# A decoder layer with a mixture of experts: tokens sorted onto pages per batch, and five full pages taken through the experts right behind the last logits

**Profile.** One profiled execution on the slowest core, in us unless ns is written; L12 is line 12 of the kernel. 1 busy time (PEld: TensorE's weight loads), 2 busy tenths in 40 slices (PEclk: granted clock), 3 DMA queues, 4 the chain that ended last, 5 costly groups with the idle time before them and its releaser, 6 DMA issues.

```text
span 430.8 us, 7968 instructions
## 1 busy us (share of the span) xinstructions
PE 379.1 (88%) x2708; PEld 275.2 (64%) x2709; DVE 240.7 (56%) x609; ACT 147.9 (34%) x179; POOL 153.2 (36%) x231
## 2 busy tenths in 40 slices
PE   6999869999989999899999889805899999999970
PEld 6755548666567656686656587804577777777760
DVE  3472337855467854577653477497225565555561
ACT  2335621445443345414445301070323323233220
POOL 2052211123241132341122650063405666666652
PEclk9899999999999999999999899955569999999995
DMA  8940000000050000120000490010101111110000
GB/s 261 375 170 2 2 31 20 1 2 2 2 195 0 0 0 0 49 97 0 0 0 0 135 344 17 2 49 12 50 2 30 50 45 42 41 56 27 23 20 0
DMA packets 19139, 23.18 MB, mean 54 GB/s; under 512 B 1912, under 2 KB 16022, under 8 KB 19120
## 3 DMA queue, kind: packets, MB, share of 16 engines
q1 hardware_dynamic: 14800, 16.61, 11.5%
q0 software_dynamic: 2208, 4.21, 3.2%
q10 hardware_dynamic: 2112, 2.11, 1.4%
HBM read 19.58 MB, written 5.12 MB: 57 GB/s over the span
## 4 chain that ended last, share of the span: by engine, by line
PE 62%; DVE 17%; issue 6%; ACT 6%; POOL 5%; DMA 2%; ACTq 0%; DVEq 0%; POOLq 0%
PE bank L631 10%; PE s_banks L702 8%; PE bank L717 8%; PE s_banks L951 7%; PE bank L974 7%; PE bank L772 4%; ACT at_space L486 4%; PE bank L962 3%; PE s_banks L747 2%; PE s_banks L956 2%; POOL at_space L349 2%; PE bank L616 2%; DMA tok<-x_rows,take 2%; POOL out L441 1%; DVE mx L1159 1%
## 5 line engine op out<-in xcount | busy, mean ns | idle before, releaser
L486 ACT ACTIVATE at_space<-s_banks 128x2048 f32<-128x2048 f32 x40 | 75.2, 1879 | 90.9 <-PE s_banks L702 90.9
L349 POOL TENSOR_SCALAR_AFFINE_SELECT at_space<-at_space 128x512 f32<-128x512 f32 (+1 forms) x56 | 38.4, 700 | 121.7 <-ACT at_space L486 121.7
L702 PE MATMUL s_banks<-qk_space 32*128 32x128 f32 (+3 forms) x512 | 45.8, 460 | 1.7 <-ACT at_space L486 1.2
L717 PE MATMUL bank<-at_space,batch_space 128*32 128x128 f32 (+3 forms) x512 | 39.5, 451 | 4.1 <-POOL at_space L349 3.8
L717 PEld LDWEIGHTS bank<-at_space,batch_space 128*32 128x32 f32 x512 | 15.4, 112 | 30.4 <-issue 18.2
L702 PEld LDWEIGHTS s_banks<-qk_space 32*128 32x128 f32 x512 | 22.4, 184 | 14.6 <-issue 5.9
L441 POOL DMA_INDIRECT out<-tok,put x23 | 24.0, 1042 | 18.9 <-POOL put L426 18.9
L1101 DVE COPY batch_space<-bank 128x512 f32<-128x512 f32 x16 | 11.1, 691 | 32.8 <-PE bank L717 32.8
L360 POOL TENSOR_TENSOR rstd<-ve,half 128x2 f32<-128x2 f32 x16 | 11.3, 707 | 46.7 <-DVE ve L1123 46.6
L550 ACT ACTIVATE tok<-s_banks 128x512 f32<-128x512 f32 x23 | 13.8, 600 | 38.9 <-PE s_banks L956 38.9
L616 PE MATMUL bank<-ident 128*128 128x128 f32 x170 | 25.2, 308 | 1.6 <-POOL ident L323 1.6
(11 more groups left out here) (209 smaller groups left out, 859.6 us busy)
## 6 DMA issues: line engine op xcount, KB each, us to landing
w_lo<-in_L_ffn_W SPq DMA_DIRECT2D x1, 4096.0 KB, 16.9
at_space<-in_L_ffn_W SPq DMA_DIRECT2D x1, 4096.0 KB, 15.7
x_rows<-xr ACTq DMA_DIRECT2D x4, 514.0 KB, 3.3
tok<-in_x SPq DMA_DIRECT2D x4, 512.0 KB, 4.5
tok<-in_ctx SPq DMA_DIRECT2D x4, 512.0 KB, 4.6
xr<-in_x SPq DMA_DIRECT2D x4, 512.0 KB, 3.5
out<-tok,put POOLq DMA_INDIRECT x23, 2.5
at_space<-in_L_attn_Wq SPq DMA_DIRECT2D x1, 256.0 KB, 2.9
```

Of the source, the lines that this page charges most:

```text
L349: ins = nc.gpsimd.affine_select(out=diag, in_=diag, compare_op=ALU.is_ge, fill=zero, base=0, pattern=[[0, diag.shape[1]], [1, P]], channel ...
L486: nc.scalar.activation(at[:, unit % 5 * STRIPS:(unit % 5 + 1) * STRIPS, :], s_space[:], ACT.Square, scale=float(F) ** -0.5).then_inc(s_tak ...
L702: last = nc.tensor.matmul(s_bank[a][:, col:col + L - j * P], k_all[rows, chunk, j * P:(j + 1) * P], q_of[parity][rows, chunk, j * P:L], st ...
L717: last = nc.tensor.matmul(av_bank[32 * a:32 * a + 32, j * P:L], v_ext[:, j, head_of(hg, a), :], at[:, unit * STRIPS + a, col:col + L - j * ...
```

**Starting point.**

- time, median of three: 428.56 us (427.27 to 431.17)
- the profiled execution: its time, its span: 432.58 us, 430.8 us
- granted TensorE clock, mean: 0.935
- TensorE busy: 379.1 us, 88%
- VectorE busy: 240.7 us, 56%
- ScalarE busy: 147.9 us, 34%
- GpSimd busy: 153.2 us, 36%
- DMA moved: 23.18 MB

**Task.**

```python
def layer(x, ctx):                       # x, ctx: (4 batches, 512 tokens, 256), f32
    # 16 heads of 16: causal attention with squared scores, normalised by their sum, then Wo
    x = layernorm(x + attn(x, Wq, Wk, Wv, Wo))
    # one head of 256, causal softmax
    x = layernorm(x + xattn(x, ctx, ctx, WK, WV, WQ))
    t = x.reshape(-1, 256)               # 2048 tokens
    logits = (t @ w_red) @ normalised_rows(wg).T     # 8 experts
    gates = softmax(logits)
    idx, score = argmax(gates), max(gates)           # one expert for each token
    h = gelu(t @ W1[idx] + b1[idx])      # 256 -> 512
    o = (h @ W2[idx] + b2[idx]) * score  # 512 -> 256
    return layernorm(t + o)
```

**Patch.**

- The table of rows in DRAM has 23 x 128 slots and is in the order of pages: 128 slots that belong to one expert. It is filled in the setup with rows that lie outside the output. Each round ranks its 512 tokens among those placed before (`rank`, `slots`), gives out new pages, and GpSimd stores the rows to their slots with four indirect DMAs. A row carries its token's number.
- In the last stage, pages that the first three batches have filled are found and listed first (`full_pages`, `order_pages`, `first_lists`); at least five must be full. SyncE fetches these five with plain DMAs, and their first products stand right behind the last logits; the other experts are listed after the last batch is placed.
- SyncE fetches all pages; the indirect gathers on GpSimd are gone. The index of the output rows is copied from the fetched rows by VectorE.
- The biases are split in the setup and go over DRAM; W2 is loaded in four parts, and its high and low halves are done within the last stage, the low ones all on VectorE. Logits in a round come before the last half of the attention.

```diff
-    SORTED = TILES + E - 1
-    ROW = C + 1
+    ROW = C + 2
+    EARLY = -(-(ROUNDS * L - E * (P - 1)) // P)          # 5
 # SyncE
+            sp.dma_start(x2_rows.rearrange("(t p) c -> p t c", p=P),
+                         xr[:, 0:1, :].to_broadcast([P, SORTED, ROW])).then_inc(filled, 16)
...
+            def fetch(i, c):
+                if not (isinstance(i, int) and i * XG + c < XG):
+                    sp.wait_ge(o_ready, i * XG + c + 1 - XG)
+                row = sp.value_load(row_of[0:1, part(i * XG + c, 1)], min_val=0, max_val=(SORTED - 1) * P)
+                sp.dma_start(xg[c % XG], x2_rows[bass.ds(row, P), :]).then_inc(fetched[c % XG], 16)
+
+            sp.wait_ge(ordered, 1)
+            sp.wait_ge(rows_stored, 16 * TT * ROUNDS)
+            for c in range(EARLY):
+                fetch(0, c)
...
+            sp.wait_ge(rows_stored, 16 * TILES)
+            for c in range(EARLY, XG):
+                fetch(0, c)
 # GpSimd
+            def sorted_rows(b):
+                ready = fixed(pool, waited, b * 2 + 2)
+                for t in range(TT):
...
+                    nc.gpsimd.indirect_dma_start(
+                        out=x2_rows, out_offset=bass.IndirectOffsetOnAxis(ap=slot_i[:, t:t + 1].bitcast(U32), axis=0),
+                        in_=xr[:, t, :], in_offset=None,
+                        bounds_check=last_slot, oob_is_err=False).then_inc(rows_stored, 16)
...
                 for n in range(2):
                     low_half(i, n)
-
+                sorted_rows(i)
+                rows_free(i)             # waits until the four have landed
+
+            power(2 * ROUNDS)
             for e in range(2 * ROUNDS, E):
                 low_half(0, e)
-            power(2 * ROUNDS)
             power(2 * ROUNDS + 1)
-            for e in range(W2_POOL):
-                pool.wait_ge(w2_rounded, e + 1)
-                nc.gpsimd.tensor_tensor(w2_lo[:, e], ...)
+            sorted_rows(ROUNDS)
 # ScalarE
-                act.wait_ge(row_ready, b + 1)
-                act.dma_start(x2_rows.rearrange("(t p) c -> p t c", p=P)[:, part(b, TT), :], xr[:]).then_inc(rows_stored, 16)
...
             s = s_jobs(ROUNDS)
+            for e in range(3):
+                high_half_2(e)
             softmax(ROUNDS)
-            gates(ROUNDS)
-            act.wait_ge(w2_loaded, 16)
-            for e in range(E):
-                nc.scalar.activation(w2_hi[:, e], w2_lo[:, e].bitcast(F32), ACT.Copy).then_inc(w2_rounded, 1)
+            for e in range(3, E):
+                high_half_2(e)
 # TensorE
+            def rank(b, bank):
+                pe.wait_ge(hot_ready, b + 1)
+                ranks = bank[:, TT * E:(2 * TT + 1) * E].rearrange("p (t e) -> p t e", e=E)
+                nc.tensor.matmul(ranks, ones[:], placed_before[:].unsqueeze(1).to_broadcast([P, TT + 1, E]), start=True, stop=False)
+                for t in range(TT):
+                    nc.tensor.matmul(ranks[:, t + 1:], ones[:], onehot[:, t:t + 1, :].to_broadcast([P, TT - t, E]),
+                                     start=False, stop=False)
+                nc.tensor.matmul(ranks[:, 0:TT], earlier[:], onehot[:], start=False, stop=True).then_inc(ranked, 1)
...
             last_key = keys(ROUNDS, 1)
-            keep_clock(4)
+            pe.wait_ge(full_ready, 1)
+            full_before()
+            keep_clock(3)
             exps = cross_scores(last_key, [2, 3])
             done = probs_T(exps, 0)
             keep_clock(5)
             cross_out(0, done)
+            pe.wait_ge(full_ready, 2)
+            bank, job = g_slot()
+            list_by(bank, 0, page_col[:, 0:1])
+            list_by(bank, 32, page_e[:, 0:1]).then_inc(g_full, 1)
             done = probs_T(exps, 1)
             keep_clock(8)
             cross_out(1, done)
             rows_T(ROUNDS, 0)
-            keep_clock(14)
+            keep_clock(4)
+            s_free()
+            tile_T(0, 0)
+            keep_clock(6)
             rows_done = rows_T(ROUNDS, 1)
-            keep_clock(4)
-            logits(rows_done)
-            pe.wait_ge(hot_ready, B)
-            nc.tensor.matmul(banks[0][:, 0:TILES * E]..., earlier[:], hot, start=True, stop=True)
-            nc.tensor.matmul(banks[1][:, 0:TILES * E]..., ones[:], hot, start=True, stop=True).then_inc(counted, 1)
-            pe.wait_ge(place_ready, 1)
-            for t in range(TILES):
-                last = nc.tensor.matmul(banks[2][:, 0:2 * SORTED], lo_hot[:, t, :], place[:, t, :], ...)
-            pe.wait_ge(bias_stacked, 64)
-            keep_clock(10)
-            rows_T(0, 0)
-            keep_clock(3)
-            rows_T(0, 1)
+            tile_T(0, 1)
+            keep_clock(2)
+            bank = logits(rows_done)
             pe.wait_ge(w1_halved, E)
+            pe.wait_ge(ones_ready, 1)
+            pe.wait_ge(ordered, 1)
+            pe.wait_ge(b1_back, 16)
             known = {}
             up(0, 0, known, (1,))
+            rank(ROUNDS, bank)
             up(0, 1, known, (2,))
-            rows_T(0, 2)
+            tile_T(0, 2)
+            pe.wait_ge(experts_known, 1)
+            list_by(av_bank, 0, page_e[:, 0:1]).then_inc(listed, 1)
+            pe.wait_ge(g_empty, g.value(g.at))
+            pe.wait_ge(b2_back, 16)
             pe.wait_ge(w2_halved, E)
             step(0, 0, known, (3,))
+            pe.wait_ge(routed, 1)
             step(0, 1, known, (4,))
 # VectorE, last stage
+            low_halves([0])
             cross_scores(range(2))
             columns(1)
+            bookkeeping()                # 10 small operations
+            full_pages()                 # 6
+            own(nc.vector.tensor_tensor(two_rows[:], ident[:, 0:1], ident[:, 1:2], ALU.add))
+            nc.vector.tensor_scalar(ones_r, ones[:], two_rows[:, 0:1], None, ALU.mult).then_inc(ones_ready, 1)
+            low_halves([1])
             cross_scores(range(2, TT))
+            order_pages()                # 6
             probs_T(0)
             cross_out(0)
+            first_lists()                # 3
             probs_T(1)
+            dve.wait_ge(rows_sent, ROUNDS + 1)
             rows(ROUNDS, 0)
+            low_halves([2, 3])
             cross_out(1)
             columns(0)
             rows(ROUNDS, 1)
+            tile_T(0, 0)
             columns(1)
+            tile_T(0, 1)
+            low_halves([4])
             logits(ROUNDS)
             gates(ROUNDS)
+            slots(ROUNDS)                # 14
+            bookkeeping(more=False)      # 4
+            tile_T(0, 2)
+            last_list()
+            low_halves(range(5, E))
```

More of the change, by code:

```diff
@@ L166, in decoder_layer @@
         rev_e = sb("rev_e", [P, E])
[L167 to L175, removed]
@@ L184, in decoder_layer @@
-        take = sb("take", [P, XG], I32)
-        put = sb("put", [P, 2], I32)
-        xg = [tok[:, i, 0:ROW] for i in range(4)] + [xr[:, 2 + i, :] for i in range(2)]
+        page_col = sb("page_col", [P, 3])
+        iota_s = sb("iota_s", [P, SORTED])
+        weigh_e = sb("weigh_e", [P, E])
+        seg = sb("seg", [P, E])
+        slot_i = sb("slot_i", [P, TT], I32)
+        token_of = sb("token_of", [P, TT], I32)
+        tile_e = sb("tile_e", [P, SORTED], I32)
+        token = xr[:, :, C + 1:C + 2].bitcast(I32)
@@ L188, in decoder_layer @@
+        page_e = sb("page_e", [P, 2])
+        open_e = sb("open_e", [P, 2, E])
+        full_page = sb("full_page", [P, 1], BF16)
+        place = sb("place", [P, 6])
+        placed_at = sb("placed_at", [P, SORTED])
+        row_of = sb("row_of", [P, SORTED], I32)
+        hot4 = sb("hot4", [P, E])
+        put = sb("put", [P, XG], I32)
+        spare = at[:, 4 * STRIPS:, :].rearrange("p a l -> p (a l)")
+        xg = [spare[:, i * ROW:(i + 1) * ROW] for i in range(XG)]
         hT = [[w[:].rearrange("p k n -> p (k n)").rearrange("p (k t) -> p k t", k=HK) for w in w_in[n]] for n in ("k", "v")]
-        act_h = [tok[:, 2 + i, 512:512 + HID] for i in range(2)]
+        act_h = [tok[:, i * HID:(i + 1) * HID] for i in range(2)]
@@ L299, in _ @@
             step(ROUNDS - 1, last=True)
-            sp.dma_start(bias_raw[:, 0:HID], b1).then_inc(bias_loaded, 16)
-            sp.dma_start(bias_raw[:, HID:HID + C], b2).then_inc(bias_loaded, 16)
             sp.wait_ge(av_full, B * GROUPS)
[L304 to L309, removed]
+            for n in range(W2_LOADS):
+                some = slice(n * E // W2_LOADS, (n + 1) * E // W2_LOADS)
+                sp.dma_start(w2_lo[:, some].bitcast(F32), W2[some].rearrange("e (k p) c -> p e k c", p=P)).then_inc(w2_loaded[n], 16)
+            def fetch(i, c):
[7 more added lines that the diff above has]
+                fetch(0, c)
+            sp.wait_ge(bias_stored, 32)
+            sp.wait_ge(var_ready, 4 * B)
+            sp.dma_start(b1_halves[0:2].rearrange("r (e n) -> r e n", e=E).bitcast(F32), bias_rows[:, :, 0:HID]).then_inc(b1_back, 16)
+            sp.wait_ge(hot_ready, B)
```

(119 more changed lines are left out.)

354 lines of the change are left out of this document (169 added, 185 removed).

**Effect.** New time over old: 0.9638, so faster.

The kernel takes 413.54 us (412.69 to 414.36) where before takes 428.89 us, measured beside it: a ratio of 0.9638, 95% interval 0.9587 to 0.9689, or 15.4 us less. The profiled execution of before (432.58 us, span 430.8) lay 3.7 us above its median and that of after (414.16 us, span 412.4) 0.6 above its own, so the two traces differ by 18.4 us, not by 15.4.

The account below looks back on a forecast made before the run. The prediction held that only the routing chain bounds the kernel where the change acts: 428.6 − 16 (routing) − 4 (tail) + 1.5 (GpSimd's stores and setup) gives 410 us, range 400 to 423.

Parts of the forecast that it names:

- the one from the routing: Between the last logits and the first tile's second half: the routing chain of 25.3 us goes, winning 16 us.
- the one at the end: Last tiles' stores, every 3.15 us on GpSimd: gathers and index copies leave GpSimd, taking some 4 us off.
- the second half of the first tile 16 us sooner: First tile's second half: starts near 279 + 6 + 11 = 296 us instead of 312.16, still at the low clock.
- What was put behind the logits: Two first products, last batch's gates, slots and experts, some 25 vector operations, three low halves of W2: 11 us allowed.
- 6 us for the list of full pages: Ahead of the last logits: listing full pages puts some 30 vector operations of about 0.20 us on the path.
- 1.5 for the setup and GpSimd's stores: GpSimd's four indirect stores and their landing before a variance power, with the longer setup: 1 to 2 us added.
- the rounds taken as even: Three rounds: logits come earlier, but 24 vector operations and seven small matmuls are added; no net change.
- The tail: Last tiles' stores at the end: each waits 0.79 us for an index copy; some 4 us less forecast.

**Why the prediction was right, and where it was not.**

The kernel became 15.4 us faster (428.89 to 413.54 us) where 410 us was forecast, within 400 to 423. The direction and the size came out, but not by the steps given. Of the two gains that were forecast, the one from the routing came to half of what was said and the one at the end to little over a third, some 11 us less together. The tiles in between, of which the prediction said nothing since it held that only the routing bounds the kernel there, made up for most of it: from the second half of the first tile to TensorE's last product the traces differ by 9.15 us. That the time still came out near the forecast is in part luck.

**The main cause of the measured gain.** Two things make it together, and by the medians neither gives half of it alone. One is what the prediction counted: the routing and the gathers are gone from the end, through the early pages and SyncE's fetches. The other was in none of its terms: the form of two small products that add the biases in each tile. The change stacks the biases over 128 partitions (zeros in 126), where before they stood on 2. With these products alone put back on 2 partitions, the changed kernel took 422.58 us, 8 to 9 us more. With them alone changed to 128, the kernel before took 425.71 us, 3.8 us less. So the form is worth about 4 us by itself and 8 to 9 beside the rest; the rest is worth some 7 us by itself (2 to 13 by the interval) and about 12 beside the form; and some 4 to 5 of the 15.4 us come only where both are. No run takes the rest apart, the early pages from SyncE's fetches for one.

On 2 partitions the weight load waits 0.37 us, and the next one 0.25; on 128 the loads run ahead of the products, and a tile's products cost TensorE 0.71 us less. The clock came back sooner too, in both kernels: in the changed one to 2.4 GHz 4.5 us behind the start of the first tile's second half, and 9.2 us behind it with the 2-partition form; in the kernel before at 310.5 us into the execution with the 128-partition form, and at 320.6 without. Of the 8 to 9 us, 3.3 lie in the first two steps behind that start (13.22 against 9.94 us), where the clock was still low; later tiles took 4.57 us each and not 4.31.

The Trainium skill, "TensorE: Matmul & The Clock Gate", "Step-by-step: what each phase is for", says that weight loads are pulled ahead of running products when row groups don't conflict or the load goes to the background buffer, and that the number of rows doesn't change a load's time. The trace agrees on the time (0.18 us with 2 rows, 0.19 with 128) and shows that a 2-row load among 128-row ones was not run ahead; which of the two conditions failed isn't shown here.

**Why each of the two needs the other.** In the kernel before, GpSimd's loop of index copies, gather, scatter and power went round in 4.72 us for a tile, next to TensorE's 4.54. With the 128-partition products alone it went round in 4.73, and TensorE waited 9.1 us for gathers, where it had waited 0.8. The other way round, with SyncE's fetches but the products on 2 partitions, a tile took 4.57. With both it took 4.31. Before the change the trace showed TensorE busy through and GpSimd idle in places, but that idle time was the 0.8 us between each index copy and the indirect DMA that uses it: it was part of the loop's round.

**The step that failed: the second half of the first tile 16 us sooner.** That half begins with the transposition of the tile's hidden rows. It came 7.8 us sooner (312.16 to 304.40). What was put behind the logits was sized rightly: 11 us allowed, 10.20 measured. What was put ahead of them was not: 6 us for the list of full pages were forecast, with 1.5 for the setup and GpSimd's stores, and the logits ended 15.2 us later (279.00 to 294.20). The parts:

- 1.6 us lay in the setup, as forecast with the rounds taken as even.
- Some 5 us are GpSimd's wait for the landing of the third round's stores, ahead of the variance power (GpSimd's operation that makes the factor of a normalisation out of a variance); 1 to 2 were allowed for it and the setup together. The landing took 6.76 us beside the load of W2, and TensorE stood 4.3 us for the normalisation that follows, in which its granted clock fell to 0.50. With that wait alone moved behind the power, the normalisation came 3.8 us sooner relative to the heads, and the logits 5.4.
- The other 8 us lie about the list of full pages. No run left the list out, so this part is read from the trace and not shown by itself. The list was counted as vector operations of 0.2 us one behind the other. But its first matmul stands in TensorE's order ahead of the last cross scores, so these waited 4.7 us for it, and then for six products that only keep the clock (1.49 us). In that wait the clock, back at 1.00 for 3.3 us, fell to 0.50 again, and the cross scores took 4.79 us and not 3.29. From the keys to the last cross scores it took 12.29 us and not 4.66, and from these to the output products 7.44 and not 4.87; a part of that is the clock that the wait for the stores had brought down.
- The low halves of W2 that VectorE does there add little: with all of them moved behind the list, the logits came 1.0 us sooner and the kernel took 417.54 us, 4.0 more.

These 15.2 us ahead of the logits are most of the 23 us that were won behind them, which is why the early pages brought less than the trace of before seemed to offer.

**The early products.** That two products stand right behind the last logits brings little by itself: with both put behind the list of experts (and VectorE's low halves beside them) the kernel took 416.27 us, 1.7 us more by the ratios and 2.7 by the medians. What the five full pages bring by being ready was not tried alone.

**The tail.** Some 4 us were forecast, 1.5 came. The prediction read GpSimd's 0.79 us ahead of each store as a wait for the index copy, which was done on GpSimd in 0.19 us. The copy left GpSimd, but between VectorE's last operation and the store 0.74 us remain in the chain:

```profile
402.50 0.42 DVE tok L1522
402.96 0.74 issue
403.70 1.04 POOL out L489
```

So the stores of the last tiles come every 2.89 us (400.81, 403.70) and not every 3.15: only the copy's own time went, and the 0.74 us stand ahead of a store whichever engine makes the copy.

**The rounds.** They came out even as forecast: the last transposition of the heads is 1.57 us later than before, and the first power of the first round already 1.8 (69.22 to 71.01). GpSimd's wait for its stores was 2.6 and 1.7 us in the first two rounds, and the rounds were even with it.

**What to carry to other kernels.**

- Read the short instructions of a loop as closely as the long ones: two products on 2 of 128 partitions among full ones cost their neighbours about as much as themselves, 0.71 us of a 4.54 us tile together, and padding them with zeros cost nothing on TensorE.
- Where two engines go round at nearly the same period (4.54 and 4.72 us here), shortening either alone shows little (3.8 us for the one that was tried alone, 8 to 9 beside the other); look for the second one before a change is dropped, and for the third (the fetch, 4.31) after.
- Work that takes a chain off the end by doing it sooner must be placed in every engine's order: one matmul that waited 4.7 us in TensorE's order held up all behind it, and the clock fell to 0.50 in that wait. A wait for stores to land belongs behind what others wait for: moving one behind a variance power brought the logits 5.4 us forward.

**What the runs showed of the hardware.**

- A vector operation beside GpSimd's own tensor operations took nearly twice as long: the first low half of W2 on VectorE took 2.20 us while GpSimd did its low halves of W1, and one of the same size took 1.22 us at 269.91, when GpSimd was idle. The Trainium skill, "SBUF — State Buffer", "SBUF: two separate sides", states that the two engines share a pair of ports and that the loser waits for a whole instruction; the trace agrees in kind. It cost the kernel little here: with VectorE's low halves moved behind the logits, these came only 1.0 us sooner.
- The last of four indirect stores of 129 KB each landed 6.76 us after its start while W2 was being loaded, and GpSimd stood 5.9 us for them, where it stood 2.6 and 1.7 us in the two rounds before, and the rows of one page came back to the chip in 2.02 us in the quiet expert stage.
